# A five-stage transformer pipeline: loads of the first group ahead of the weights, an order of steps per kind of period, and another PSUM bank for the first stage

**Trace summary.** The page is one execution under the profiler, slowest core; times in us unless marked ns, Lnnn a source line. Parts: engine busy times, 40 slices in busy tenths (PEclk is TensorE's granted clock), DMA queues, the critical chain, the costliest instruction groups (busy, mean ns, idle before and its releaser), DMA issues.

```text
span 1407.9 us, 27832 instructions
## 1 busy us (share of the span) xinstructions
PE 1210.9 (86%) x10338; PEld 839.6 (60%) x10338; DVE 1095.4 (78%) x2838; ACT 872.3 (62%) x1684; POOL 773.5 (55%) x766
## 2 busy tenths in 40 slices
PE   0265767898989999898989899998989898989888
PEld 0143445575766757575757676675757576666565
DVE  3445758798988989898989888897989898766543
ACT  1032536585767677676758586676857585856554
POOL 4212141647465665747574757556475747465765
PEclk9755668999999999999999999999999999999999
DMA  5000000101010100101010101001010101000000
GB/s 165 18 16 12 16 12 16 26 16 34 17 33 16 24 18 11 39 9 34 16 34 16 34 16 33 11 10 38 9 33 16 34 1 34 15 9 15 9 8 9
DMA packets 63845, 32.68 MB, mean 23 GB/s; under 512 B 29280, under 2 KB 63072, under 8 KB 63328
## 3 DMA queue, kind: packets, MB, share of 16 engines
q1 hardware_dynamic: 63712, 30.90, 8.3%
HBM read 24.73 MB, written 4.19 MB: 21 GB/s over the span
## 4 chain that ended last, share of the span: by engine, by line
PE 43%; DVE 34%; ACT 8%; POOL 7%; issue 4%; SPq 3%; DMA 1%; POOLq 0%; DVEq 0%; ACTq 0%
PE py L643 9%; DVE gw L1111 4%; POOL xn L787 4%; PE pa L481 3%; DVE q_st L990 3%; PE pg L626 2%; SPq L354 2%; PE pa L445 2%; PE pa L469 2%; DVE am L1048 2%; PE pg L627 2%; PE pg L628 2%; PE pu L628 2%; PE pu L626 2%; PE pu L627 2%
## 5 line engine op out<-in xcount | busy, mean ns | idle before, releaser
L822 POOL TENSOR_TENSOR hu<-gw,us 128x512 f32<-128x512 f32 x256 | 328.8, 1291 | 361.2 <-DVE gw L1111 288.1
L643 PE MATMUL py<-wd_s,hu 128*128 128x128 f32 x2048 | 286.6, 285 | 2.5 <-ACT side L759 2.5
L643 PEld LDWEIGHTS py<-wd_s,hu 128*128 128x128 f32 x2048 | 268.4, 198 | 27.0 <-ACT side L759 3.8
L749 ACT ACTIVATE tg<-pg 128x512 f32<-128x512 f32 x256 | 153.1, 598 | 194.4 <-PE pg L628 194.4
L990 DVE TENSOR_REDUCE q_st<-pa 128x4 f16<-128x480 f32 x256 | 168.2, 657 | 75.5 <-PE pa L445 75.3
L1111 DVE SCALAR_TENSOR_TENSOR gw<-tg,pg 128x512 f32<-128x512 f32 x256 | 173.2, 677 | 58.9 <-ACT tg L749 57.1
L763 ACT ACTIVATE us<-pu 128x512 f32<-128x512 f32 x256 | 153.6, 600 | 8.6 <-PE pu L628 3.8
L787 POOL TENSOR_SCALAR xn<-x,mv,lnr 128x128 f32<-128x128 f32 x192 | 152.0, 804 | 5.1
L689 ACT ACTIVATE probs<-pa 120x512 f32<-120x512 f32 x256 | 138.8, 596 | 24.8 <-PE pa L469 23.6
L445 PE MATMUL pa<-kbd,qkht 128*128 128x480 f16 x256 | 103.0, 402 | 41.1 <-DVE q_st L990 21.8
L685 ACT ACTIVATE st_t<-pa 128x992 f16<-128x992 f16 x64 | 63.9, 999 | 84.6 <-PE pa L457 84.6
(11 more groups left out here) (185 smaller groups left out, 2663.2 us busy)
## 6 DMA issues: line engine op xcount, KB each, us to landing
xin<-in_x SPq DMA_DIRECT2D x16, 256.0 KB, 2.9
xres<-in_x SPq DMA_DIRECT2D x16, 256.0 KB, 3.0
kbd<-qkht SPq DMA_DIRECT2D x256, 7.5 KB
out_x<-acc SPq DMA_DIRECT2D x16, 256.0 KB, 4.0
ctxt_a<-in_ctx_t SPq DMA_DIRECT2D x16, 240.0 KB, 2.7
ctxt_b<-in_ctx_t SPq DMA_DIRECT2D x16, 240.0 KB, 3.4
ctxn_b<-in_ctx SPq DMA_DIRECT2D x16, 240.0 KB, 4.0
wd_s<-in_wd SPq DMA_DIRECT2D x1, 1024.0 KB, 6.7
```

The source lines that it names most:

```text
L643: mm = pe.matmul(py[:, j, :], hu[:, u % 3, j * S:(j + 1) * S], wd_s[:, u, :], start=(half == 0 and j == 0), stop=(half == 1), skip_group_c ...
L749: act.activation(tg[:, u % 2, :], pg[:, :], ACT.Tanh, scale=0.5 / WSCALE).then_inc(tg_done.sem, 1)
L822: pool.tensor_tensor(hu[:, u % 3, :], gw[:, u % 3, :], us[:, u % 3, :], ALU.mult)\
```

**Starting point.**

- median of 3 runs: 1400.01 us (1399.2 to 1408.97)
- the profiled execution: time, span: 1409.71 us, 1407.9 us
- busy, share of the span: TensorE, its weight loads: 86%, 60%
- VectorE, ScalarE, GpSimd: 78%, 62%, 55%
- chain of work that ended last, by engine: PE 43%, DVE 34%, ACT 8%, POOL 7%, issue 4%, SPq 3%
- TensorE's granted clock in the first eight of 40 slices, tenths: 9 7 5 5 6 6 8 9, then 9 throughout
- first and last eviction of the first stage's transposes: 43.5 us, 1141.8 us

**Reference program.**

```python
x = x + _L0_xattn_ref(_layernorm(x), ctx_1024, ...)   # 16 heads of 8, keys and values from 120 context rows
x = x + _L0_ffn_ref(_layernorm(x), w1, conv_w, conv_b, w2)   # 128 -> 512 -> 128, quantised
x = x + _L1_xattn_ref(_layernorm(x), ctx_1024, ...)   # one head
x = x + _L1_ffn_ref(_layernorm(x), gate_w, Wg, Wu, Wd)   # 8 experts of width 256

# inside _L0_xattn_ref
q = rms_norm((x @ Wq + bq).reshape(B, S, H, HD), gq)
k = rms_norm(kv[:, :, 0], gk)                         # kv = ctx @ Wkv + bkv
attn = softmax(q k^T / sqrt(HD)); out = (attn v) @ Wproj + bproj
# inside _L0_ffn_ref
weight_quant(w) = clip(round(w / mean|w|), -1, 1) * mean|w|   # needed for w1 and w2
```

**Change tried.** The first stage's input transposes, q projection and the transposes of q and k move to bank BM. The loads are parted in those that the first stage needs (`head_in`), issued first, and the rest (`rest_in`, `wg_in`, `wu_in`), issued on ScalarE's queue. The preparation of the weights becomes a stage w of five steps, which runs in the second period. It gets buffers of its own: `hr` for w1 and w2, `h2` for the gate weights and the experts' buffers for the up weights. Some clearing goes from GpSimd to VectorE, that of `kbd` behind the first layer norm, and the clearing of all PSUM banks but BO is left out. The layer norm adds a negated mean. `TURNS` has a string for every engine and kind of period.

```diff
-BANK = {"xn1t": S0, "q": S1, "k": S0, "v": S1, "qkht": S0, "d": S1}
+BANK = {"xn1t": BM, "q": BM, "k": S0, "v": S1, "qkht": BM, "d": S1}
...
 TURNS = {
-    "pe": ("cacaccbacaccacaabdcbacacaabccdabcdacbndacaccbaabcbbaacaccnbacadcbbabbdccaccanbccaaccaaabcn"
-           "dbacdcabccnacanabcacccaabdccnabdccadbacbca"),
...
+    "pe": {
+        "n": "nnnnnnn",
+        "wna": "nnwwaanaaaaaaaaaaananaaaaaaaaanwawaaanaaawaaaaaaaaaaaa",
+        "nab": "aaaaaaaababbaaababaabnanbabbbabnaaaanbaabaabbabaanaabbabanabaabnabaaababa",
...
+        "nabdc": ("cbacnacaaccbacaccaacabaacabcdadbcadbaccacabcaaabcbcaaccbabdcbnacnbbcbcbanccadcabcdcbaaacaadcbcad"
+                  "bnccaacdccbccancnbacacacccdbacdbacca"),
...
+        "c": "cccccccccccccccccccccccccccccccccccccccccccccccc",
+    },
...
+        w_steps = ["wabs", "wint", "gate", "wg", "wu"]
...
+            groups = {"w": 0 if n == 1 else None, "n": n, "a": a, "b": b, "d": d, "c": c}
+            kind = "".join(stage for stage in groups if groups[stage] is not None)
...
-            for stage in TURNS[engine]:
+            for stage in TURNS[engine][kind]:
                 step = next(steps[stage])
-                if groups[stage] is not None:
-                    do[stage](step, groups[stage])
+                do[stage](step, groups[stage])
...
@@ sync
             sp.dma_start(xin[:, :, :], x_g[0]).then_inc(xin_in.sem, 16)
+            for dst, src in ((id_f[:, :], ident), (wq_s[:, :], wq)):
+                sp.dma_start(dst, src).then_inc(head_in.sem, 16)
             sp.dma_start(ctxt_a[:, :, :], ctxt_g[0]).then_inc(ctxa_in.sem, 16)
-            for dst, src in small:
-                sp.dma_start(dst, src).then_inc(small_in.sem, 16)
-            sp.dma_start(w_stage, wg).then_inc(wg_in.sem, 16)
+            for dst, src in ((wk_s[:, :], wkv[:, 0:D]), (wv_s[:, :], wkv[:, D:2 * D]), (bq_s[:, :], row(bq)),
+                             (bk_s[:, :], row(bkv[0:D])), (bv_s[:, :], row(bkv[D:2 * D])), (gq_s[:, :], row(gq)),
+                             (gk_s[:, :], row(gk))):
+                sp.dma_start(dst, src).then_inc(head_in.sem, 16)
...
-            sp.wait_ge(wg_used.sem, 1)
-            sp.dma_start(w_stage, wu).then_inc(wu_in.sem, 16)
...
@@ scalar
+            for dst, src in ((w1_f, w1t), (w2_f, w2t), (wp_s[:, :], wproj), (bp_s[:, :], row(bproj)),
+                             (cw_s[:, :, :], conv_w), (cb_s[:, :], conv_b), (aw1_s[:, :], aw1t), (aw1b_s[:, :], aw1b),
+                             (aw2_s[:, :, :], aw2t), (a2b_s[:, :], row(aw2b)), (gate_f[:, :], gate),
+                             (wd_s[:, :, :], wd)):
+                act.dma_start(dst, src).then_inc(rest_in.sem, 16)
+            act.dma_start(wg_f, wg).then_inc(wg_in.sem, 16)
+            act.dma_start(wu_f, wu).then_inc(wu_in.sem, 16)
...
+                elif step == "wg":
+                    act.wait_ge(wg_in.sem, 16)
+                    act.activation(wg_h[:, :], wg_f, ACT.Copy, scale=WSCALE).then_inc(w_hi.sem, 1)
...
@@ gpsimd
+                pool.tensor_scalar(lnm[:, n, :], mv[:, n, :, 0], -1.0, 1.0, ALU.mult, ALU.mult)
...
                 for j in range(GB):
-                    ins = pool.tensor_scalar(dst[:, j, :], src[:, j, :], mv[:, n, j, 0:1], lnr[:, n, j:j + 1],
-                                             ALU.subtract, ALU.mult)
+                    ins = pool.tensor_scalar(dst[:, j, :], src[:, j, :], lnm[:, n, j:j + 1], lnr[:, n, j:j + 1],
+                                             ALU.add, ALU.mult)
...
+                    if g == 0:
+                        pool.memset(kbd[:, :, :, :], 0.0).then_inc(kbd_clear.sem, 1)
...
@@ vector
-            for psum in (pa[:, :, :], pb[:, :], pg[:, :], pu[:, :], py[:, :, :]):
-                dve.memset(psum, 0.0)
-            dve.wait_ge(small_in.sem, 16 * 21)
+            dve.memset(k_st2[:, :, :, :, :], 0.0).then_inc(zero_done.sem, 1)
+            dve.memset(q_st2[:, :, :, :, :], 0.0)
+            dve.memset(pa[:, BO, :], 0.0)
...
             dve.wait_ge(pad_done.sem, 1)
+            dve.wait_ge(head_in.sem, 16 * 9)
...
+            def do_w(step, g):
+                if step == "wabs":
+                    dve.wait_ge(rest_in.sem, 16 * 12)
...
+                elif step in ("wg", "wu"):
+                    w, lo, hi, n = (wg_f, wg_l, wg_h, 1) if step == "wg" else (wu_f, wu_l, wu_h, 2)
+                    dve.wait_ge(w_hi.sem, n)
+                    dve.scalar_tensor_tensor(out=lo[:, :], in0=w, scalar=WSCALE, in1=hi[:, :],
+                                             op0=ALU.mult, op1=ALU.subtract).then_inc(w_lo.sem, 1)
```

More of the change, by code:

```diff
@@ L59, in at @@
         return g * self.per + k
+KINDS = ("n", "wna", "nab", "nabd", "nabdc", "abdc", "bdc", "dc", "c")
 TURNS = {
-    "pe": ("cacaccbacaccacaabdcbacacaabccdabcdacbndacaccbaabcbbaacaccnbacadcbbabbdccaccanbccaaccaaabcn"
-           "dbacdcabccnacanabcacccaabdccnabdccadbacbca"),
[L67 to L70, removed]
@@ L71 @@
-    "pool": ("accbabcbcbcccbdcabbacbacabcabaaccbcaddcbdaaacancdacbabbcdabcaccnadaccaaccaaccccbbccncabacn"
-             "bccacaadadacccancabcaadaacbccacbdncbacaana"),
+    "pe": {
+        "n": "nnnnnnn",
+        "wna": "nnwwaanaaaaaaaaaaananaaaaaaaaanwawaaanaaawaaaaaaaaaaaa",
+        "nab": "aaaaaaaababbaaababaabnanbabbbabnaaaanbaabaabbabaanaabbabanabaabnabaaababa",
+        "nabd": "aabaaaannbbaaababaadbaddbbabnabaaabbdadbnaaadbaadbababnaabaadbdaabnaababanababadadaa",
+        "nabdc": ("cbacnacaaccbacaccaacabaacabcdadbcadbaccacabcaaabcbcaaccbabdcbnacnbbcbcbanccadcabcdcbaaacaadcbcad"
+                  "bnccaacdccbccancnbacacacccdbacdbacca"),
+        "abdc": ("abacaaabacaadacaacbccdaccacabaccbcaccacbcaacccabdcaaccdccbcabcddabcbbbdabccbbaccacccbccbdcbcabdc"
+                 "aaacbacbccadcabaccacabadaaaca"),
+        "bdc": "ccbccccbccdccbccbcccbcbbdcccdcbccdcbcccbbcbbcccbcdbcbcccbccdbcccbdbdccdbcbcbcbcdcdc",
+        "dc": "cccccccccccddccdcccdccdccccdccccccccdccccdccccccdccccdccdcc",
+        "c": "cccccccccccccccccccccccccccccccccccccccccccccccc",
+    },
@@ new lines @@
+    "act": {
+        "n": "nnnnnnn",
+        "wna": "nanawnawaaawaaaaanaaawanaaaaanaawaaaanaaaaaaaaaaaaaaaa",
+        "nab": "aaaaabaaaaabbaabnaababbnabbaababaaabbnaaabbaaabababaabannaababaannabbaaab",
+        "nabd": "babaaanaaadnbaabaaabbadbbbadnaabaabbbadaabbadaddaabnadabaaanbnbaabbdaaaabnbaaadadaab",
+        "nabdc": ("bcacbancaaccdaacaacacbaacbadccacacbdabcacaabbaccbbacccababndbbbaacccnacbccanaccdbdcaacbacadacbac"
+                  "cabccncacbacancdacndccabcdbcccdaacba"),
+        "abdc": ("baabacaaaacdacacbcaccacaaacbdcaccaabcccacbccccdacccbdabdbacbdccbabbdadbaaccbcaccbccacbcbcbcdaaca"
+                 "cbcbcabcaacadcbaccbaacacaadaa"),
+        "bdc": "bccccccbcccbcccdcbcbcdbcccbccdcbccbccdcbcbcbcbbccbccbcbcccbddcbdbccdcccbbdbcccdbccd",
+        "dc": "ccdcccccccccdccdccccccddcccccccdcccdccccccdccccccccdcdccdcc",
+        "c": "cccccccccccccccccccccccccccccccccccccccccccccccc",
+    },
@@ new lines @@
+    "dve": {
+        "n": "nnnnnnn",
+        "wna": "nnwaawnaaaanaaaaaawaaannaaaaaaaaaaaaaawaaaaawaaaaaaana",
+        "nab": "abaaaabaaanaabaanabbababababbbaanabaabababaaaabbnabbaanaabanaaaabbababnaa",
+        "nabd": "baanaabdaaaabababbaabbabdnabadnababandbaabadabaadnaabdaababnadababaaabnadbbabadaadaa",
+        "nabdc": ("caccabacaadaccbaaanacbaccabcbbaacdcaabbaccccaacacbcabadbcbandbbcaccbncbaabccdadcaacbacbaccancabc"
+                  "ndccdcacncacdbccacabcdcaaancdbcbccaa"),
+        "abdc": ("cadabccaaabaacabadaaccccaacdcacbcbaccccbaaccaccbaabcaaccdcbdbdbcababcbdacabcccbcaaccbccabdbccdbb"
+                 "caccaabccadbcaabcaaacdccaacaa"),
+        "bdc": "bcccccdcccbccbdcccbcbccdbccbccbcbdccbcccbccbbcbcbccbccbdccbbccbccdcdbdcbbdcbccdcdcc",
+        "dc": "cccdcccccdcccccccdcdccdcccccccdccccdccccdcccdccccccdcccdccc",
+        "c": "cccccccccccccccccccccccccccccccccccccccccccccccc",
+    },
@@ new lines @@
+    "pool": {
+        "n": "nnnnnnn",
+        "wna": "nnaawwaaaaaaaanaaaaaaaaawaaaaaaaaaanwnanaaaanaaaaaaawa",
+        "nab": "aaaaabaabababanaaabbnnabbbabbbbbaabaaaabaabanabaaaaaaaaaaannababaababbnab",
+        "nabd": "abaanbbbdbaaaababaaaaaaandbdbandbaabababaabdaaaaaabbaabdnbabnbdaanbadbbdabaaaaadnada",
+        "nabdc": ("cccbacabcbccacdababcacacdndccbbccabccbbbbabcbcccndacaccabbnccdaadbbcabcabandabccaacbaacacaacaaac"
+                  "cdnnccdnbcacaaaaccbcacadacaccaaadcaa"),
+        "abdc": ("babcaaaabcaaacdccaaacaacacbcaaaadaacddcccbbcddaacaccccbccabcccaccdabcbbccbbcdcaccbaaaacacadcbcaa"
+                 "ccccbbcbaabbdcdacccbcabababca"),
+        "bdc": "cbbbccbcdbcccdbddcccccbccdccbccccccccccbccbbccdcbccccbbccdcbcdbcccdbbdcbbcdbccbbccb",
+        "dc": "cccccdccccccdcdcccccccddccccdcccccccddccccccccdccccccdccccd",
+        "c": "cccccccccccccccccccccccccccccccccccccccccccccccc",
+    },
@@ L129, in build_program @@
         mv = sb("mv", [128, 3, GB, 2])
-        lnr, lnv = sb("lnr", [128, 3, GB]), sb("lnv", [128, 3, GB])
```

(113 more changed lines are left out.)

21 lines of the change are left out of this document (5 added, 16 removed).

**Forecast.** TensorE was taken to set the pace in the full periods, its work unchanged. Start minus 25.5, weight steps plus 4, clearing nothing, orders minus 9, full periods plus 2.5: minus 28 us, giving 1372 us, range 1350 to 1392.

**After the run.** The edit saved 2.9% of the run time.

The changed kernel takes 1362.28 us (median of 4 runs, 1359.11 to 1366.3) against 1401.61 us for the kernel before, run beside it: a ratio of 0.9712, 95% interval 0.9667 to 0.9758, so about 40 us less (0.0288 of 1401.61). The profiled execution of after took 1359.11 us with a span of 1357.3 us. It lies at the low end of its runs, and the one shown of before (1409.71 us) at the high end of its own, so the two spans differ by 50.6 us where the medians differ by 39.

What follows compares the result with a forecast made beforehand.

Steps and rivals of the forecast that it cites:

- The start: Setup: head's loads issued by about 6.5 us, first layer norm at about 10.5 us instead of 36.16; minus 25.5 us.
- The weight steps: Second period: 10.7 us of VectorE work and two ScalarE casts move into a period with VectorE partly idle; plus 4 us.
- Orders by kind of period: Filling and emptying: own orders take back some of TensorE's 36 us idle, and a little of the emptying; minus 9 us.
- The full periods: Twelve full periods: first stage joins the bank of maxima and stacks, scores' banks come free earlier; net plus 2.5 us.
- The strongest way to the other side: Full periods: projection and maxima wait on each other in the shared bank, over 2 us each; kernel takes 1405 us.

**Why the prediction was right in its direction and range, and wrong in its reason.**

The main cause of the measured 2.9% is the layer norm's last step on GpSimd. It takes 448 ns as an addition of the negated mean and 804 ns as a subtraction. Put alone into the kernel before, the addition gave a ratio to the time before of 0.9761 (about 34 us less); taken out of the changed kernel, it left 0.9963, so that nearly all of the 40 us was gone. The earlier start is the second cause: parted loads and the weight steps in the second period, with nothing else, gave about 20 us (ratio 0.9861). The new orders and banks together cost about 1.0%: the changed kernel with all orders and banks of before had 0.9619, where it has 0.9712 with the new ones.

The forecast was 1372 us, with a range of 1350 to 1392, and 1362.28 us was measured. That it came so near is luck. The kernel that the forecast really priced, the whole change but for the norm's new form, took 1399.92 us, outside the range.

- **The start, forecast at minus 25.5 us.** The mechanism was right and the size a little off: the first layer norm began at 14.17 us and not at about 10.5, which is 22.0 us earlier than before. The forecast had the head's loads issued by about 6.5 us, which held, and left some 4 us for the last to land; it was issued at 6.14 us and landed 7.4 us later, at 13.5, where the same load took 4.6 us in the kernel before.
- **The weight steps, forecast at plus 4 us.** They cost little. The start with the weight steps in the second period, and nothing else, took about 20 us off a start that came 22 us earlier. Beside the same kernel with the old start, the filling of the pipeline was 1.4 us shorter in the profile with the subtraction and 4.3 us longer with the addition, so the price lies between nothing and about 4 us.
- **Orders by kind of period, forecast at minus 9 us.** With start and addition in place, the new orders and banks made the filling 8.2 us shorter (273.2 to 265.0 us), as forecast. The step was wrong for the emptying, where the forecast had "a little" of gain and the profiles showed 8.9 us of loss (216.8 to 225.7). With the old order and banks in the full periods alone the emptying still took 227.0 us, and the first stage, whose bank was changed, has no step there: the orders of the emptying lose it. With the norm slow the filling gained nothing either (271.3 us against 271.1).
- **The full periods, forecast at plus 2.5 us.** This is the step that failed. They got 22.5 us shorter in eleven periods (77.1 to 75.1 us each). The forecast looked at banks and order only, and said that in these periods TensorE sets the pace and "not its work" changes. The norm's new form was in the diff and had no term in the sum. The page before showed what was at stake: 804 ns for that step, and 4% of the chain that ended last on that very line, some 56 us. A step at 4% of the chain is not off the path, however busy TensorE is. What the page doesn't show is the 448 ns, as no 128x128 step with an addition runs on GpSimd in the kernel before; that took a run.
- **The mechanism in the full periods.** In the kernel before TensorE waited 2.5 us per period for the quantised rows, behind the norm, and in ten of eleven periods it then worked for 3 to 7 us at 1.2 GHz, 51.2 us in all. Ten useless matmuls in that gap, with the norm left slow, kept the clock at 1.00 and brought the period from 77.1 to 75.5 us, where the faster norm brought it to 75.05. So about 1.65 of the 2.1 us can be had through the clock alone, and a busy share of 94% had hidden this. For the changed kernel the same is read from its profile, without a run of its own: TensorE waits 4.6 us per full period in sum, where it was 4.0 before, but only 13.7 us of eleven periods run at 1.2 GHz.
- **The strongest way to the other side, that the shared bank costs each full period over 2 us.** The wait that it named grew, but the cost didn't come: TensorE waits 24.1 us in ten periods for the maxima's reduction, where it was 5.5 us before, yet a period took 75.1 us with the new order and banks and 75.0 with the old ones put back in the full periods alone. With the slow norm order and banks did cost 0.6 us per full period (77.48 against 76.84 us).

The total came out near, since two misses had opposite signs: the gain of the norm, about 34 us, was left out, and orders and banks, which cost about 14 us (1.0%), were forecast as a gain of 6.5 us (minus 9 and plus 2.5).

**What to carry to other kernels.**

Price every changed line of a diff, the ones that look like a rewriting of the same sum most of all: look up its group and its share of the chain that ended last. Where TensorE is busy nearly all the time (94% here), look for its longest wait per period and at the granted clock behind it: here a wait of 2.5 us cost another 1.65 us through the clock. And when a new order comes together with other changes, run the older order with them as well: here the older orders and banks, with the same start and norm, were 1.0% faster.

**What was unexpected of the hardware.**

GpSimd's tensor_scalar of 128x128 fp32 with two per-partition scalars took 793 to 804 ns with subtract and multiply, and 448 ns with add and multiply, a factor of 1.8 (means of the groups shown above); with subtract it made no difference in which of two tiles the mean lay (794 and 793 ns). TensorE's clock fell to 0.50 beside ten of eleven idle stretches of 2.4 to 2.7 us, in a stream that was 94% busy, for 3.4 or 6.8 us at a time; with the addition alone, where that wait was 1.0 to 1.5 us, it still fell in four of eleven periods. Adding ten matmuls per period in the gap (nine of them took 2.11 us in the trace) made the kernel 17 us faster.
